# Four row pieces of the q and k stacks come by transfers instead of ScalarE copies

**Trace summary.** One profiled execution on the slowest core, in us unless ns is written; L12 is line 12 of the kernel. 1 busy time (PEld: TensorE's weight loads), 2 busy tenths in 40 slices (PEclk: granted clock), 3 DMA queues, 4 the chain that ended last, 5 costly groups with the idle time before them and its releaser, 6 DMA issues.

```text
span 1051.8 us, 18640 instructions
## 1 busy us (share of the span) xinstructions
PE 941.8 (90%) x6444; PEld 813.4 (77%) x6460; DVE 759.4 (72%) x1521; ACT 471.5 (45%) x748; POOL 343.5 (33%) x565
## 2 busy tenths in 40 slices
PE   2779998888767999999589989999999999999995
PEld 2557776667646777777577989999999999999993
DVE  7658888887745699999896642667677676765766
ACT  5457657666443100000444222466666665662332
POOL 2344334454342577776431065000000000005332
PEclk9979999999877999999699999999999999999997
DMA  8443245543201233335200075487888878755333
GB/s 322 101 101 73 61 114 141 141 96 98 51 1 45 89 115 128 111 129 171 60 28 1 1 253 200 149 263 252 266 273 281 263 252 283 241 156 152 122 122 119
DMA packets 80593, 153.16 MB, mean 146 GB/s; under 512 B 7592, under 2 KB 35368, under 8 KB 80528
## 3 DMA queue, kind: packets, MB, share of 16 engines
q1 hardware_dynamic: 73104, 129.23, 39.8%
q0 software_dynamic: 7424, 23.08, 7.4%
HBM read 98.06 MB, written 33.11 MB: 125 GB/s over the span
## 4 chain that ended last, share of the span: by engine, by line
PE 37%; DVE 8%; POOL 3%; issue 2%; ACT 1%; DMA 1%; DVEq 0%
PE psum L2238 19%; PE psum L2271 12%; POOL xg L1641 3%; PE psum L2249 3%; PE psum L2165 2%; DVE hl L1973 1%; DVE stats L1831 1%; PE psum L2157 1%; DVE xs L1825 1%; DVE xl L1962 1%; DVE n L1843 0%; PE psum L2189 0%; DVE hr L1971 0%; DVE got L2022 0%; ACT hh L1715 0%
## 5 line engine op out<-in xcount | busy, mean ns | idle before, releaser
L1273 PE MATMUL psum<-kv,toep 128*128 128x288 f32 x640 | 155.4, 406 | 0.8 <-ACT cT L1171 0.8
L1273 PEld LDWEIGHTS psum<-kv,toep 128*128 128x128 f32 x640 | 121.5, 190 | 34.5 <-ACT cT L1171 1.0
L1650 POOL DMA_INDIRECT got<-yg,slot_i x32 | 32.3, 1011 | 344.1 <-DMA yg<-yout 302.4
L2238 PE MATMUL psum<-xh,wh_g 128*128 128x256 f32 (+1 forms) x384 | 111.7, 291 | 3.5 <-issue 3.5
L1715 ACT ACTIVATE hh<-hr 128x256 fp32r<-128x256 f32 (+1 forms) x96 | 40.1, 418 | 166.4 <-DVE hr L1971 166.4
L2238 PE MATMUL psum<-xl,wh_u 128*128 128x256 f32 (+1 forms) x384 | 108.9, 284 | 0.0
L2238 PE MATMUL psum<-xl,wh_g 128*128 128x256 f32 (+1 forms) x384 | 108.7, 283 | 0.0
L2238 PE MATMUL psum<-xh,wh_u 128*128 128x256 f32 (+1 forms) x384 | 108.6, 283 | 0.0
L2238 PE MATMUL psum<-xh,wl_u 128*128 128x256 f32 (+1 forms) x384 | 108.4, 282 | 0.0
L2238 PE MATMUL psum<-xh,wl_g 128*128 128x256 f32 (+1 forms) x384 | 108.2, 282 | 0.0
L635 DVE TENSOR_REDUCE cx<-psum 128x3 f32<-128x384 f32 x128 | 67.2, 554 | 39.5 <-PE psum L855 26.4
(11 more groups left out here) (318 smaller groups left out, 2502.5 us busy)
## 6 DMA issues: line engine op xcount, KB each, us to landing
stg_g<-in_wg SPq DMA_DIRECT2D x23, 704.0 KB, 5.5
stg_u<-in_wu SPq DMA_DIRECT2D x23, 704.0 KB, 5.6
stg_d<-in_wd SPq DMA_DIRECT2D x23, 512.0 KB, 4.0
xg<-zero SPq DMA_DIRECT2D x32, 312.0 KB, 3.7
toep<-krow SPq DMA_DIRECT2D x32, 256.0 KB, 3.4
xrow<-xg SPq DMA_DIRECT2D x16, 512.0 KB, 5.0
yg<-yout SPq DMA_DIRECT2D x16, 512.0 KB, 5.5
qst<-hi SPq DMA_DIRECT2D x48, 128.0 KB, 3.3
```

Source lines behind the costliest of these rows:

```text
L1273: ins = mm(psum[:, 4 * e + lb, :].rearrange("p (b n) -> p b n", n=YROW)[:, :, 0:PAIRN], toep[e][:, d], kv[e][:, mb * B:(mb + 1) * B, :], s ...
L1650: nc.gpsimd.indirect_dma_start(out=got[i % 2][:, t, w, :], out_offset=None, in_=yg_rows, in_offset=bass.IndirectOffsetOnAxis(slot_i[:, w, ...
L2238: ins = mm(psum[0:w, f, i * J:(i + 1) * J], ww[j.wp][i][:, k, f0:f0 + w], xx[j.xe][:, k, :], start=(k == 0 and ww is wh and xx is xh), sto ...
```

**Timings so far.**

- time, median of 3 runs: 1049.16 us (1047.33 to 1050.04)
- time of the profiled execution: 1053.57 us
- its span: 1051.8 us
- TensorE matmul busy over the span: 941.8 us (90%)
- ScalarE busy over the span: 471.5 us (45%)
- window 132 to 166 us, one batch of attention: TensorE, VectorE, ScalarE, GpSimd busy: 29.29, 29.29, 23.28, 16.20 us
- DMA engines busy in that window: 0.51

**Computes.**

```python
qkv = _bitlinear(x, w_qkv).reshape(B, N, 3, H, D)
q, k, v = (qkv[:, :, 0], qkv[:, :, 1], qkv[:, :, 2])
attn = jnp.einsum('bnhd,bmhd->bhnm', q, k) * SCALE
causal = jnp.tril(jnp.ones((N, N), dtype=bool))
attn = jnp.where(causal, attn, NEG)
attn = jax.nn.softmax(attn, axis=-1)
out = jnp.einsum('bhnm,bmhd->bnhd', attn, v).reshape(B, N, C)
x = _layernorm(x + _bitlinear(out, w_proj))
...
x = _layernorm(x + _L0_xattn_ref(ctx_2048, ctx_2048, x, ...))   # long convolution
x = _layernorm(x + _L0_ffn_ref(x, ...))                         # mixture of experts
```

**Modification.** For batches 1 to 7 the four pieces that ScalarE copied are now issued by SyncE as transfers, in the same loop as the other pieces; batch 0 keeps its copies. Half 0 gets 10 transfers on SyncE's queue and semaphore instead of 7, half 1 gets 8 instead of 7. The counts that the waits compare with are less by the copied pieces of batch 0 in buffer 0. TensorE waits for `stack_copy` in batch 0 only.

```diff
--- before.py
+++ after.py
@@ -145,7 +145,8 @@
         end_a = where[0]
         KS = 3 * DH
         rec = sb("rec", [P, NG, TB, 2, 2])
-        STACK = [16 * 7, 16 * 7]
+        STACK = [16 * 10, 16 * 8]
+        COPIED = [16 * 3, 16 * 1]
         LOW = [16 * 2, 16 * 4]
         SHIFTS = [(qst, 0, 0), (qst, 0, 2), (kst, NG, 0), (kst, NG, 1)]
 
@@ -221,10 +222,14 @@
 
             return each * (b // 2 + 1)
 
+        def stack_count(b, half):
+
+            return stacked(b, STACK[half]) - (COPIED[half] if b % 2 == 0 else 0)
+
         def stack_done(eng, b):
 
             for half in range(2):
-                eng.wait_ge(s_stack[b % 2][half], stacked(b, STACK[half]))
+                eng.wait_ge(s_stack[b % 2][half], stack_count(b, half))
 
         def low_done(eng, b):
 
@@ -275,7 +280,7 @@
                 for j in range(HG):
                     rows = slice(DH * j, DH * (j + 1))
                     for dst, g0, at in SHIFTS:
-                        if j != at:
+                        if b or j != at:
                             sp.dma_start(stack_rows(dst, e, at, j), hif[rows, g0:g0 + NG, :]).then_inc(s_stack[e][j // 2], 16)
                     if j < 2:
                         sp.wait_ge(lo_ready, OG // 2 * b + OG // 4)
@@ -491,25 +496,17 @@
                 values_out(b, 0)
                 if b == 0:
                     weights_out(WT // 2)
-                if not final:
-                    copy_piece(b + 1, 1 - e, 0)
                 exponential(b, 3)
                 values_out(b, 1)
                 if b:
                     attn_columns(b - 1)
                 else:
                     weights_out(WT // 2 + 1)
-                if not final:
-                    copy_piece(b + 1, 1 - e, 1)
                 exponential(b, 4)
                 rows_out(b, 0)
                 values_out(b, 2)
-                if not final:
-                    copy_piece(b + 1, 1 - e, 2)
                 exponential(b, 5)
                 values_out(b, 3)
-                if not final:
-                    copy_piece(b + 1, 1 - e, 3)
                 exponential(b, 6)
                 rows_out(b, 1)
                 values_out(b, 4)
@@ -834,9 +831,10 @@
                 for h in heads:
                     if h % (H // 2) == 0:
                         half = h // (H // 2)
-                        pe.wait_ge(s_stack[e][half], stacked(b, STACK[half]))
+                        pe.wait_ge(s_stack[e][half], stack_count(b, half))
                         pe.wait_ge(s_low[e][half], stacked(b, LOW[half]))
-                        pe.wait_ge(stack_copy, 4 * b + 3 + half)
+                        if b == 0:
+                            pe.wait_ge(stack_copy, 3 + half)
                     if h == 0:
                         pe.wait_ge(v_sb, TB * (b + 1))
                     if h == 0 and b == 0:
```

**Estimate beforehand.** TensorE was taken to set the attention batch of about 32 us. Losses of 0.8 us for each of six middle batches and 0.2 for the first gave 5 us, less 0.5 us won on ScalarE: 1053.7 us, range 1047 to 1061.

**After the run.** New time over old: 1.0091, so slower.

The changed kernel takes 1059.85 us (median of 7 runs, 1057.01 to 1063.41) against 1050.04 us for the kernel before beside it (7 runs): a ratio of 1.0091, 95% interval 1.0062 to 1.012, or 9.8 us slower. The profiled execution's span is 1061.7 us, against 1051.8.

The account below looks back on a forecast made before the run.

Parts of the forecast that it names:

- ScalarE's time: Attention stage: 29 us of copies removed from ScalarE, almost none on the path, worth 0 to 0.3 us per batch.
- The alternative that it named, 7 us won: Freed ScalarE brings exponentials and evictions forward 1 us per batch, giving 1042 us; chance of faster 0.14.
- The delayed half: Stack transfers of an attention batch: added ones land late, so TensorE stalls about 1.4 us at the ninth head.
- a slack of 1.1 us for half 1: Before the change everything had landed by 142.66 us; the ninth head, first to need half 1, started at 143.80.
- 2.6 us of added transfer time: Four more stack pieces per batch, at 0.64 us each on the DMA engines, make the transfers 2.6 us longer.
- a stall of "0 to 1.5 us": Possible wait at a batch's first head for half 0, counted as part of the same delay, not added.
- 0.8 us for a middle batch: Loss taken for each of six middle batches, as TensorE makes up some of the stall while DVE and ScalarE catch up.
- Batch 1, given 0.2 us: Loss of 0.2 us for the first batch with moved pieces, whose heads come later after its transfers.
- 5 us less 0.5: Net forecast over the attention stage: 5 us lost to late transfers, less 0.5 us won on ScalarE.
- the range of 14 us: Forecast range for the whole kernel: 1047 to 1061 us around 1053.7 us.
- 1.9 us for three more issues: SyncE's half 0 grows from 7 to 10 transfers, issued 1.9 us later, at 0.6 us per issue.

**Why the prediction was right, and what was off in it.**

**The outcome.** The change moves four copies per batch from ScalarE to SyncE's transfers, and the kernel becomes slower by 0.91% (0.62% to 1.2%). The main cause is that TensorE now waits at the first head of the maxima of a batch (head 0) for the last transfer of half 0 of the stacks: 9.2 us over six batches in the trace, 7.4 of them new. The attention stage is 10.3 us longer. That is 7.4 us of new waits and about 5 us more at the low clock in batches 2 to 7, less 2.5 us by which batch 1 became shorter. Two runs isolate it. With all the transfers of the change kept, but the four q pieces of half 0 issued from 1.2 us sooner on, the kernel took 0.9985 (0.9965 to 1.0006) of the time before, and the wait was gone in each of these batches. With only the one transfer that belongs to half 1 moved, it took 1.0001 (0.9977 to 1.0024).

**ScalarE's time was worth almost nothing: right, but for one batch.** The prediction gave the removal of 29 us of copies 0.5 us, because TensorE sets the batch and, where it waits, waits for GpSimd's mask. With the copies of batches 2 to 7 left out and nothing in their place the kernel took 1.0003 (0.9986 to 1.0021) of the time before. The alternative that it named, 7 us won, falls. What it missed, and that run leaves in place, is batch 1: there TensorE stood 2.43 us before head 0 until ScalarE's third copy was done (76.29 us, head 0 at 76.50). With the copies gone and the transfers early enough, that batch took 32.6 us for 36.0; with the change itself, 33.5. So the change won about 2.5 us there, which the measured 9.8 us already contain.

**The delayed half: right in kind, but the wait was put at the wrong head.** The prediction put the stall of about 1.4 us at the ninth head, where it had computed a slack of 1.1 us for half 1 and 2.6 us of added transfer time, and gave head 0 a stall of "0 to 1.5 us" as part of the same delay. The ninth head never waited: in the batch that the prediction worked from, both halves and the low pieces were there at 146.31 us, 1.3 us before it at 147.58. Two terms were off. All stacks together were complete 1.4 us later against the first issue (17.1 for 15.7 us), not 2.6; and the wait at head 0 itself pushes the ninth head back. The wait was at head 0, of just the 1.4 us, in the same batch. I had seen only that head 0 did not wait before, not by how much: the landing of the last transfer of half 0 (issued at 130.67 us, landed 3.4 us later at 134.07, head 0 at 137.66) was in the trace of the kernel before, and gave a slack of 3.6 us. The three transfers more took 5.0 us.

**The size: too small by half.** 0.8 us for a middle batch was taken, on the guess that TensorE makes up part of the wait. It makes up none: batches at the full clock grew from 31.5 to 31.8 us to 33.1 and 33.2, by 1.5 us, with waits of 1.2 and 1.4 us in them. Batch 1, given 0.2 us, waited 1.9 us for the transfer, but in place of 2.4 us for the copy, and became shorter. And the prediction left out the clock: in two of the batches the granted clock was low right behind the wait (0.57 over 8 us, 51 matmuls in place of 82), and these grew by 4.6 and 3.3 us. Over batches 2 to 7 the low clock costs about 5 us more than before, an estimate from the batch lengths; that the waits brought it on is likely, not shown. That the 9.2 us of waits come near the measured 9.8 is chance: 7.4 us of new waits and 5 us of low clock, less 2.5 us in batch 1, make up the difference. 5 us less 0.5 was forecast, 9.8 came, and the range of 14 us held it.

**Issue time is the smaller half of lateness.** The prediction counted 1.9 us for three more issues; it was 2.2. It did not count that a transfer issued behind a longer backlog also takes longer to land: 6.2 us for 3.4. In one batch of each kernel, the last transfer of half 0 landed 7.1 us after the first issue with seven transfers, 11.1 us with nine and 12.15 with ten. The larger step lies between seven and nine, so even two moved pieces use up the slack: that kernel took 1.0042 (1.0025 to 1.0059), with waits for a transfer in three batches. And it works the other way too: with four q pieces issued early, the tenth transfer landed 4.4 us after its issue for 6.1.

**What stays open.** With the three pieces of half 0 moved and the fourth still copied, the kernel took 1.0167 (1.0145 to 1.0189), slower than with all four moved, and its tenth transfer landed 6.4 to 7.5 us after the issue in place of 5.7 to 6.6, behind the same nine. No run explains it. Issuing four of GpSimd's transfers later shortened the landing by only 1.0 us in the mean (5.2 for 6.2 us), and that kernel took 1.0134 (1.0098 to 1.017), so what makes up the rest was not taken apart further. Nor was the low clock: no run separates it from the waits.

**What to carry to other kernels.**

Before moving work from an engine to a queue, take from the trace when the last transfer of the group that a wait counts has landed, and compare it with the waiter; the slack of that group (here 3.6 us) is what can be spent, and a transfer at the back of a busy queue costs its issue and a longer landing. Do this for every batch and every producer that the waiter counts: here batch 1 was held by a copy, the later ones by nothing. An engine with 25 us less to do gives nothing where no other engine waits for it. If the transfers have to be added, start the group as soon as its first inputs are there: a start 1.2 us earlier made the group complete 3.1 us sooner and gave back the whole 0.9%.

**What the runs showed of the hardware.**

A transfer of 128 KB between partitions landed 2.4 us after its issue when few stood ahead of it, 3.2 to 3.7 us as the seventh of a batch (6.1 in batch 1), and 5.5 to 7.5 us as the ninth or tenth, in a stretch in which the DMA engines were 0.9 busy (130 to 142 us of the changed kernel). As the tenth it landed after 4.2 to 5.5 us where the first four were issued early. SyncE's own issue instruction grew from 0.59 to 0.93 and 1.34 us at that place in the queue. And a wait of TensorE of 1.75 us was followed by a granted clock of 0.57 over 8 us, and the batch grew by 4.6 us; behind waits of 1.2 and 1.4 us the clock stayed full, and a batch without such a wait had 0.95.
